# Masks turned on TensorE from SBUF, halo scores on 128 partitions, halo norm and item 0 reordered in the experts' stage

## The diff under test

`prepare` now loads the operands of heads 0 and 1, turns mask and low scores with TensorE straight from SBUF with a selecting matrix, expands head 0's mask, and copies it into the operand rows. Halo scores fill 128 partitions (4 key chunks x 32 rows) in place of 32 x 2048; V's bias is added in `attend`. The halo's maximum goes over partitions by two small matmuls, its products with V form four column groups issued together in the last head, and are folded by one matmul; the row sum comes from V's column of ones. The halo norm runs in `ffn` during items 0 and 1. In `ffn` the first chunk's turn is split into halves, item 0's gate and up products stand ahead of routing, the router's bias is added on VectorE, and the first two `down` splits follow the routing's exponent. Two inputs of `prepare` share memory with `gu_w` and `xin`, whose loads come one head later.

The diff, cut to its core:

```diff
+def load_masks(sp, qa, em, h, c, landed):
+    for kc in range(KCH):
+        at = c * P // 2 + kc * HD
+        sp.dma_start(qa[2 * HD:3 * HD, h % 2, kc, c * CHUNK:(c + 1) * CHUNK], em[at:at + HD, h % EMS]).then_inc(landed, 16)
...
+for u in range(4):
+    sp.wait_ge(parts_stored[u], 16 * (NU // 4))
+for h in range(2):
+    load_operands(sp, scr, qa, ka, h, 0, max_in[h])
+for h in range(2):
+    load_operands(sp, scr, qa, ka, h, P // 2, exp_in[h])
...
-sp.wait_ge(out_stored, 16 * 3)
-for u in range(4):
-    sp.wait_ge(parts_stored[u], 16 * (NU // 4))
+sp.wait_ge(expanded, 1)
+for c in range(QCH):
+    load_masks(sp, qa, em, 0, c, mask_at[0][c])
...
-for j in range(KT):
-    pool.wait_ge(v_packed, j // 2 + 1)
-    values = v[:, :, j, 0:HD]
-    nc.gpsimd.tensor_tensor(values, values, bv_all[:].rearrange("p (h d) -> p h d", h=HEADS), ALU.add).then_inc(v_biased, 1)
-pool.wait_ge(v_biased, 2 + KT)
...
-for c in range(KCH):
-    act.wait_ge(scores_ready, c + 1)
-    nc.scalar.activation(hs[:, c * CHUNK:(c + 1) * CHUNK], ps_qk[0:HROWS, c], ACT.Copy, scale=1.0 / SCORE_UNIT).then_inc(scores_copied, 1)
-act.wait_ge(scores_copied, KCH)
+act.wait_ge(scores_ready, 1)
+nc.scalar.activation(hs[:], ps_qk[:, 0], ACT.Copy, scale=1.0 / SCORE_UNIT).then_inc(scores_copied, 1)
+act.wait_ge(scores_copied, 1)
+act.wait_ge(v_packed, KT // 2)
...
-dve.wait_ge(low_masked, 1)
-dve.wait_ge(masks_ready, 1)
+dve.wait_ge(mt_ready, 1)
+nc.vector.tensor_copy(mt[:].rearrange("p n b -> p (n b)"), mask_at_ps).then_inc(mt_done, 1)
+dve.wait_ge(mt_done, 1)
+nc.vector.tensor_copy(em[:, 0].rearrange("p (b t) -> p b t", t=BLK),
+                      mt[:, 0].unsqueeze(2).to_broadcast([P, CB, BLK])).then_inc(expanded, 1)
+dve.wait_ge(low_ready, 1)
+nc.vector.tensor_scalar(low_t[:].rearrange("p n b -> p (n b)"), low_at_ps, SCORE_UNIT / MASK_K, None, ALU.mult).then_inc(low_turned, 1)
+dve.wait_ge(low_turned, 1)
+dve.wait_ge(expanded, 1)
...
-def halo_score(m):
-    c, oh = divmod(m, HALVES)
-    if m == 0:
-        pe.wait_ge(halo_bd_ready, HALVES)
-        pe.wait_ge(x_ready, NU)
-    mm = nc.tensor.matmul(ps_qk[0:HROWS, c], halo_bd[:, oh].rearrange("p t h -> p (t h)"),
-                          full_k[:, oh, c * CHUNK:(c + 1) * CHUNK], start=(oh == 0), stop=(oh == HALVES - 1))
-    if oh == HALVES - 1:
-        mm.then_inc(scores_ready, 1)
+def halo_scores():
+    pe.wait_ge(halo_bd_ready, HALVES)
+    pe.wait_ge(x_ready, NU)
+    for oh in range(HALVES):
+        for c in range(KCH):
+            last = nc.tensor.matmul(ps_qk[c * HROWS:(c + 1) * HROWS, 0], halo_bd[:, oh].rearrange("p t h -> p (t h)"),
+                                    full_k[:, oh, c * CHUNK:(c + 1) * CHUNK], start=(oh == 0), stop=(oh == HALVES - 1))
+    last.then_inc(scores_ready, 1)
+def own_blocks(dst, src, rows):
+    per = NBLK // SEG
+    placed = dst.rearrange("p (n s q) -> p n s q", n=HEADS, q=per)
+    half = P // 2
+    for c in range(QCH):
+        for q in range(per):
+            last = nc.tensor.matmul(placed[c * half:(c + 1) * half, :, :, q], src[:, q * NBLK:(q + 1) * NBLK],
+                                    rows[:, c * HROWS:(c + 1) * HROWS], start=True, stop=True)
+    return last
...
+halo_scores()
+pe.wait_ge(v_packed, KT // 2)
+pe.wait_ge(masks_ready, 1)
+own_blocks(mask_at_ps, maskb, chosen).then_inc(mt_ready, 1)
+pe.wait_ge(low_masked, 1)
+own_blocks(low_at_ps, low, small[:, C_SEL:C_SEL + P // 2]).then_inc(low_ready, 1)
...
@@ attend @@
+HALO_MASK, HALO_MAX, GATHER_AT, SPREAD_AT = (4 * TILES + r for r in (1, 7, 12, 18))
+HALO_EXP_AT, TURN_AT = (5 * TILES + r for r in (10, 28))
+HALO_V, HALO_COPY, HALO_FOLD, HALO_HEADS, HALO_TOKEN, HALO_VAR = (ALL + r for r in (2, 6, 8, 9, 12, 13))
...
-sp.dma_start(mask_in[:], scr["mask"].rearrange("n q k -> q n k")).then_inc(mask_read, 16)
...
-load_max(0)
-sp.dma_start(low_in[:], scr["lowm"].rearrange("n q k -> q n k")).then_inc(low_read, 16)
...
+for j in range(KT):
+    values = v[:, :, j, 0:HD]
+    nc.gpsimd.tensor_tensor(values, values, bv_all[:].rearrange("p (h d) -> p h d", h=HEADS), ALU.add).then_inc(v_biased, 1)
...
-PART = SEQ // HALO_PARTS
-def halo_mask(i):
-    if i == 0:
-        dve.wait_ge(rows_in, 16 * (3 * HALO + 1))
-    hs3 = hs[:, i * PART:(i + 1) * PART].rearrange("p (b t) -> p b t", t=BLK)
-    blocks = slice(i * PART // BLK, (i + 1) * PART // BLK)
-    nc.vector.scalar_tensor_tensor(hs3, hmask[:, blocks].unsqueeze(2).to_broadcast([HROWS, PART // BLK, BLK]), MASK_K, hs3,
-                                   ALU.mult, ALU.add).then_inc(chain, 1)
-def halo_max(i):
-    steps[0] += 1
-    dve.wait_ge(chain, steps[0])
-    step_(nc.vector.reduce_max(hmx[:, i:i + 1], hs[:, i * PART:(i + 1) * PART], AX_X))
...
+def halo_mask():
+    dve.wait_ge(rows_in, 16 * (KCH * HALO + HALO + 2))
+    step_(nc.vector.scalar_tensor_tensor(hs[:].rearrange("p (b t) -> p b t", t=BLK),
+                                         hmask[:].unsqueeze(2).to_broadcast([P, CHUNK // BLK, BLK]), MASK_K,
+                                         hs[:].rearrange("p (b t) -> p b t", t=BLK), ALU.mult, ALU.add))
+def halo_max():
+    nc.vector.reduce_max(hmx[:], hs[:], AX_X).then_inc(halo_part_max, 1)
...
-def halo_product(r):
-    k = r - HALO_V
-    if k == 0:
-        wait_s1(S1["halo", 0])
-    if 0 <= k < KT:
-        nc.tensor.matmul(halo_o, ptr[:, k * HROWS:(k + 1) * HROWS], v[:, :, k, 0:HD], start=(k == 0), stop=False)
-    if k == KT:
-        nc.tensor.matmul(halo_o, plt[:], v[0:NBLK, :, KT, 0:HD], start=False, stop=True).then_inc(out_ready, 1)
+def halo_products():
+    wait_s1(S1["halo"])
+    pe.wait_ge(s1_free, S1["turn"] + 1)
+    for i in range(KT // 4):
+        for g in range(4):
+            k = 4 * i + g
+            at = k % (CHUNK // P) * P + k // (CHUNK // P) * HROWS
+            nc.tensor.matmul(halo_o[g * HROWS:(g + 1) * HROWS], ptr[:, at:at + HROWS], v[:, :, k, 0:USED],
+                             start=(i == 0), stop=(i == KT // 4 - 1 and g > 0))
+    nc.tensor.matmul(halo_o[0:HROWS], plt[:], v[0:NBLK, :, KT, 0:USED], start=False, stop=True).then_inc(out_ready, 1)
+def halo_fold():
+    pe.wait_ge(out_copied, 1)
+    nc.tensor.matmul(halo_f, sums[:], ho[:], start=True, stop=True).then_inc(out_summed, 1)
...
@@ ffn @@
+def first_turn():
+    act.wait_ge(turned, 1)
+    nc.scalar.activation(x_hi[:, 0, 0, TAPS - 1:], gu[:, 1, 0], ACT.Copy).then_inc(hi_half, 1)
+    act.wait_ge(xt_half, 1)
+    nc.scalar.activation(x_hi[:, 0, 1, TAPS - 1:], gu[:, 1, 1], ACT.Copy).then_inc(x_hi_ready, 1)
...
+if ch == 0 and e == 0:
+    front_exp(0)
+    for i in range(DOWN_AHEAD):
+        split_down(i)
...
-for i in range(DOWN_AHEAD):
-    split_down(i)
-front_turn(0, 0, True, 0, 0)
-front_exp(0)
+nc.scalar.activation(hstd[:, 0:1], hmv[:, 1:2], ACT.Sqrt, bias=eps[0:HALO, 0:1]).then_inc(halo_std, 1)
+first_turn()
...
+def first_x():
+    dve.wait_ge(turned, 2)
+    nc.vector.tensor_copy(xT[:, 0, 1, TAPS - 1:], gu[:, 1, 1]).then_inc(xt_half, 1)
+    dve.wait_ge(hi_half, 1)
+    nc.vector.tensor_copy(xT[:, 0, 0, TAPS - 1:], gu[:, 1, 0]).then_inc(xt_ready, 1)
+    dve.wait_ge(xt_half, 1)
+    dve.wait_ge(xt_ready, 1)
+    nc.vector.tensor_tensor(x_lo[:, 0, 0, TAPS - 1:], xT[:, 0, 0, TAPS - 1:], x_hi[:, 0, 0, TAPS - 1:], ALU.subtract)
+    dve.wait_ge(x_hi_ready, 1)
+    nc.vector.tensor_tensor(x_lo[:, 0, 1, TAPS - 1:], xT[:, 0, 1, TAPS - 1:], x_hi[:, 0, 1, TAPS - 1:], ALU.subtract).then_inc(x_lo_ready, 1)
+def halo_ln():
+    dve.wait_ge(halo_std, 1)
+    nc.vector.reciprocal(hstd[:, 1:2], hstd[:, 0:1]).then_inc(halo_seq, 1)
+    dve.wait_ge(halo_seq, 1)
+    nc.vector.tensor_scalar(xh[:], xh[:], hmv[:, 0:1], hstd[:, 1:2], ALU.subtract, ALU.mult).then_inc(halo_norm, 1)
+def halo_columns():
+    dve.wait_ge(halo_turned, 1)
+    nc.vector.tensor_copy(xT[:, 0, :, 0:HALO], haloed).then_inc(halo_seq, 1)
+    nc.vector.tensor_copy(x_hi[:, 0, :, 0:HALO], haloed).then_inc(halo_seq, 1)
+    dve.wait_ge(halo_seq, 3)
+    nc.vector.tensor_tensor(x_lo[:, 0, :, 0:HALO], xT[:, 0, :, 0:HALO], x_hi[:, 0, :, 0:HALO], ALU.subtract).then_inc(halo_x_ready, 1)
...
+if ch == 0 and e == 0:
+    dve.wait_ge(route_ready, 1)
+    front_c(0, routed)
+    front_d(0, 0, 0)
+if ch == 0 and e == 1:
+    halo_columns()
...
+if ch == 0 and e == 0:
+    for a, ready in ((0, hi_half), (1, x_hi_ready)):
+        pe.wait_ge(ready, 1)
+        for dst, which in ((g, 0), (u, 1)):
+            nc.tensor.matmul(dst, gu_hi[:, 0, which, half[a]], x_hi[:, 0, a, now:], start=(a == 0), stop=False)
+            nc.tensor.matmul(dst, gu_lo[:, 0, which, half[a]], x_hi[:, 0, a, now:], start=False, stop=False)
+    pe.wait_ge(x_lo_ready, 1)
+    for dst, which in ((g, 0), (u, 1)):
+        for a in range(HALVES):
+            last = nc.tensor.matmul(dst, gu_hi[:, 0, which, half[a]], x_lo[:, 0, a, now:], start=False, stop=(a == HALVES - 1))
...
+if ch == 0 and e == 0:
+    pe.wait_ge(router_in, 16 * 2)
+    front_route(0, 0, routed).then_inc(route_ready, 1)
+if ch == 0 and e == 1:
+    halo_turn()
```

(170 more changed lines are left out.)

252 lines of the change are left out of this document (115 added, 137 removed).

## The computation

```python
# per sequence of 2048 tokens, 16 heads of 16; n = 64 blocks of 32 tokens
low = einsum('bnd,bmd->bnm', Qh, Kh) * SCALE          # scores of block means
row_max = low.max(-1); norm = low - row_max + band * 5000
hi_mask = norm >= (256th largest of norm, per head)    # 64 x 64 mask per head
hi = scores of the chosen block pairs, max_vals = their maximum per token
out = (softmax-like sum over chosen blocks + 32 * exp(low - row_max - 1e4 * hi_mask) @ Vh) / den
x = layernorm(x + out)
# experts on each token
combine = top-2 of softmax(x @ router_w + router_bias)
routed = combine[15] * x + sum_e combine[e] * (silu(x @ gate[e]) * (x @ up[e])) @ down[e]   # 15 experts
gate = causal convolution over 3 tokens; shared = silu(gate) * (x @ shared_up) @ shared_down
x = layernorm(x + shared + routed)
```

## The kernel as it stood

| | us |
|---|---|
| median of 3 runs (668.16 to 693.87) | 673.76 |
| profiled execution | 672.48 |
| its span (slowest core; others from 657.4) | 670.6 |
| TensorE, VectorE, ScalarE, GpSimd busy | 586.8, 506.6, 404.9, 166.9 |
| 111.4 to 124.0 us: TensorE busy, granted clock | 4.39, 0.56 |
| 200 to 333 us: TensorE, VectorE, ScalarE busy (of 133) | 126.65, 123.32, 112.06 |
| 504.4 to 520.0 us: TensorE busy, granted clock | 7.74, 0.53 |

### One profiled run, no edit

One profiled execution on the slowest core, in us unless ns is written; L12 is line 12 of the kernel. 1 busy time (PEld: TensorE's weight loads), 2 busy tenths in 40 slices (PEclk: granted clock), 3 DMA queues, 4 the chain that ended last, 5 costly groups with the idle time before them and its releaser, 6 DMA issues. The chain is left out here.

```text
span 670.6 us, 12410 instructions; the slowest of 8 cores (657.4 to 670.6 us)
## 1 busy us (share of the span) xinstructions
PE 586.8 (88%) x4645; PEld 235.8 (35%) x4645; DVE 506.6 (76%) x851; ACT 404.9 (60%) x785; POOL 166.9 (25%) x228
## 2 busy tenths in 40 slices
PE   3657865789997999999999999999984999899993
PEld 1422531212232223222233323233324456556552
DVE  2678773598998799999988998998103686777655
ACT  0323211006987689889888898998684688524221
POOL 6422331020122012211122012110002477523321
PEclk9777797557999799999989999999995899999998
DMA  8131103561439644553324432522004000000000
GB/s 240 44 105 53 48 0 66 92 87 28 73 55 199 163 80 86 114 82 72 63 53 81 75 57 54 83 46 41 9 1 157 1 1 1 0 1 33 1 1 31
DMA packets 34753, 41.54 MB, mean 62 GB/s; under 512 B 11652, under 2 KB 25222, under 8 KB 34566
## 3 DMA queue, kind: packets, MB, share of 16 engines
q1 hardware_dynamic: 33686, 39.40, 28.2%
q10 hardware_dynamic: 1008, 1.36, 0.8%
HBM read 31.67 MB, written 4.85 MB: 54 GB/s over the span
## 5 line engine op out<-in xcount | busy, mean ns | idle before, releaser
L885 DVE TENSOR_REDUCE mx<-s 128x1 f32<-128x1024 f32 x256 | 298.1, 1217 | 21.7 <-PE s L1023 19.9
L848 ACT ACTIVATE pt<-s 128x512 f32<-128x512 f32 x512 | 273.2, 598 | 47.7 <-PE s L1039 44.6
L1023 PE MATMUL s<-ka,qa 64*128 64x512 f16 x512 | 171.1, 412 | 4.3 <-DVE mx L885 3.2
L1039 PE MATMUL s<-qa,ka 64*128 64x512 f16 x512 | 162.8, 391 | 8.4 <-issue 6.0
L1065 PE MATMUL acc<-pt,v 128*32 128x256 f32 x2048 | 166.6, 398 | 0.7
L1065 PEld LDWEIGHTS acc<-pt,v 128*32 128x32 f32 x2048 | 41.1, 108 | 103.8 <-ACT pt L848 57.0
L1039 PEld LDWEIGHTS s<-qa,ka 64*128 64x128 f16 x512 | 36.2, 93 | 113.4 <-ACT pt L848 80.7
L776 POOL TENSOR_TENSOR mb<-mfull,down 128x8 f16<-128x8 f32 x16 | 3.2, 202 | 233.2 <-DVE mfull L889 233.2
L1332 ACT ACTIVATE sg<-gu 128x512 f32<-128x512 f32 x32 | 19.1, 596 | 62.6 <-PE gu L1565 62.5
L1276 POOL TENSOR_TENSOR h_lo<-hh,h_hi 128x512 f16<-128x512 f32 x32 | 37.2, 1165 | 68.0 <-ACT h_hi L1320 68.0
L1465 DVE SCALAR_TENSOR_TENSOR ysum<-yd,comb,ysum 128x256 f32<-128x256 f32 x120 | 49.7, 476 | 1.1 <-PE yd L1589 1.0
(11 more groups left out here) (251 smaller groups left out, 665.4 us busy)
## 6 DMA issues: line engine op xcount, KB each, us to landing
qa<-s_q SPq DMA_DIRECT2D x96, 128.0 KB, 3.8
ka<-s_k SPq DMA_DIRECT2D x96, 64.0 KB, 3.9
qa<-em SPq DMA_DIRECT2D x256, 16.0 KB, 1.8
xt<-in_xt SPq DMA_DIRECT2D x4, 512.0 KB, 9.5
s_k<-parts SPq DMA_DIRECT2D x8, 256.0 KB, 3.2
gu_w<-in_gate SPq DMA_DIRECT2D x1, 1920.0 KB, 10.4
gu_w<-in_up SPq DMA_DIRECT2D x1, 1920.0 KB, 9.3
down_w<-in_down SPq DMA_DIRECT2D x1, 1920.0 KB, 7.3
```

The costliest lines, as they stand in the source:

```text
L848: nc.scalar.activation(pt[:, tile % PTS], s2[:, entry % RINGS], ACT.Exp, scale=1.0 / SCORE_UNIT).then_inc(s2_free, 1)
L885: nc.vector.reduce_max(mx[:, h % TINY, tq, half:half + 1], s1[:, entry % 2].rearrange("p a k -> p (a k)"), AX_X).then_inc(s1_free, 1)
L1023: mm = nc.tensor.matmul(s1[:, entry % 2, w % 2], qa[0:ROWS, h % 2, kc, tq * P:(tq + 1) * P], ka[0:ROWS, h % 2, kc * CHUNK:(kc + 1) * CHUNK ...
L1039: nc.tensor.matmul(s2[:, entry % RINGS], ka[ROWS:P, h % 2, k * P:(k + 1) * P], qa[ROWS:P, h % 2, k // 4, c * CHUNK:(c + 1) * CHUNK], start ...
```

## Timing with the edit

Change in run time: -3.5%.

| | before | after |
|---|---|---|
| median, us | 671.89 | 648.55 |
| profiled execution, us | 672.48 | 647.11 |
| its span (slowest core), us | 670.6 | 645.3 |

The ratio is 0.9652, with a 95% interval of 0.9611 to 0.9692: 3.5% faster.

What follows compares the result with a forecast made beforehand. Bounds: TensorE idle at attention's start, VectorE pacing attention, TensorE feeding ScalarE slowly in the last head and at the experts' start. 9 + 4 + 4.5 + 1.6 + 3 = 22 us, from 672 to 650 us, range 642 to 660.

Steps and rivals of the forecast that it cites:

- Handover: From the written mask (106.2 us) to attention's first product (124.16): first product near 115, about 9 us saved, all on the path.
- Attention: VectorE paces attention: eight maskings and eight maxima become one of each, and one turn replaces four; 4 us saved.
- Last head: Attention's last head: ScalarE's 6.9 us of waits for halo products become about 2.7 us in four column groups; 4.5 us saved.
- Halo norm out of attention: End of attention: `att` ends at 502.35 but the halo norm holds the stage until 503.95; 1.6 us saved.
- Experts' start: First gate product some 6 us sooner, less table load (1.28) and routing between items 0 and 1 (2 to 4); 3 us net.
- The strongest way to the other side: VectorE's savings become TensorE waits, halo lump stalls ScalarE, routing cancels item 0's gain; 664 us; within 2% 0.11, slower 0.01.

## Looking back

### Why the prediction was right, and where a step was not

The forecast was 650 us (642 to 660), from five terms that save 22 us; 648.55 was measured. The medians of the program's stages over the cores fell by 25.8 us in sum.

- **Handover, 9 us forecast: right.** The main cause of the outcome is the shorter way from the written mask to attention's first product, 18.15 to 8.75 us, 9.4 of the 25.8 us. The mask is turned on TensorE from SBUF and no longer stored to HBM and loaded in turned order, and the operand loads of the first two heads are issued ahead of the stage. Both were needed: with the mask sent through HBM again it is 14.75 us, with the operand loads of the first two heads back at the stage's start 15.15. Before, these loads were hidden behind the mask's way; with that short, left late they cost 6.4 us. The forecast named the mask's way and the halo scores' earlier end, and not the loads that the diff moves ahead. How much the earlier end was worth is not shown by a run; before, the second stage opened 0.4 us behind the halo scores' copy on every core, 5.4 us after the mask's instruction, and only then was the mask loaded.
- **Attention, 4 us forecast from fewer maskings and maxima on VectorE: the size was nearly right (5.35), the reason was not.** That step took VectorE's time as path time. With the whole 6.4 us of those operations added again, attention grew by 3.0 us (2.4 to 4.2 by the spread of like runs), so VectorE's time is about half on the path. The heads that held them got only 0.8 us shorter (88.9 to 88.1), since the halo's new exponent and turn lie there too; the heads that held the four turns of the halo's exponents got 6.2 us shorter (86.4 to 80.2). The forecast gave the turns no price of their own, and no run undid them alone, so their share is read from these times. That 4 came near 5.35 is partly luck.
- **Last head, 4.5 us forecast from four column groups for the halo's products with V: right.** Measured 4.2. With the 16 products in one group (a quarter of TensorE's output columns) they took 7.59 in place of 2.08 us and the stretch grew from 33.2 to 38.8. The Trainium skill, in TensorEngine Tiling (Array Packing), section Theoretical Speedup, gives up to 4x for a dimension of at most 32; by these rows it is 3.6x.
- **Halo norm out of attention, 1.6 us forecast: right**, 5.5 to 3.9 us from the last exponent to the next stage's first addition.
- **Experts' start, 3 us net forecast: right as a balance, by luck.** The forecast's own parts (6 us sooner, less 1.28 us for loading ScalarE's table for the root, less 2 to 4 us for the routing between the first two items) give 0.7 to 2.7 us and not 3. Both sides came out larger. The first silu comes 8.6 us sooner (20.9 to 12.3), the table load included. From there to the last silu it takes 136.35 in place of 130.75, so 5.6 us are given back. 7.5 us are lost by item 3 (9.2 to 16.8 us after the first silu), and 2.0 won back later, most of it at the second chunk's routing (7.3 to 5.8 us between two silus), which no run took apart. Before, VectorE routed while TensorE computed item 0 (its long part from 521.1 to 525.2 us); now it routes while items 1 and 2 wait. With that part moved behind item 1's product, item 3 was on time and item 4 came 9.5 us after it; first to last silu took 138.5 us. The hole moved with VectorE's routing, so the routing makes it, and another order does not take it away.
- **Not forecast: 2.25 us in the search.** V's bias moved out of the stage in which VectorE searches. With it moved back the search took 59.5 us, as before (59.4), in place of 57.15. Beside one of GpSimd's additions of this bias, a one-column step of VectorE on SBUF took about 0.5 us where it takes 0.16 alone.

The strongest way to the other side, at 664 us, supposed that freed VectorE time turns into waits and that the moved routing gives back what item 0 gains. Both happened in part: half of the first, 5.6 of 8.6 us of the second. The turns and the search filled the gap, so it is partly luck that the total came so near to 650.

Left open: what lengthens the first chunk's routing itself. Its long part took 4.1 us before and 7.7 us after (490.4 to 498.1), the same operations. On core 2 the 3.6 us lie in four places only: a comparison (0.22 to 0.71), the scans (0.45 to 1.85), a product (0.22 to 1.07) and a scaling (0.19 to 1.05). At each a GpSimd operation was in flight, a weight split or a part of item 0's product, which fits the search's finding, but no run took them away.

### What to carry to other kernels

Where a first product waits for two things that run side by side, price them together: here with one of the two left as it was, 14.75 or 15.15 of 18.15 us stayed, and with both changed 8.75. Ask too what holds the stage itself open. Work on an engine that is 93% busy (VectorE, 123.32 of 133 us) is not 93% on the path; a few added operations measure the share, and the time from head to head shows which part paid. Reordering a stage's start pays only as far as the engine that now comes late has room in the items behind.

### What the runs showed of the hardware

- GpSimd's operations in SBUF hold up VectorE's operations with two SBUF inputs and not those with one in PSUM. In the search of the kernel before, a 128x1 step with two SBUF inputs took 158 ns alone and up to 1128 ns when a GpSimd operation was in flight, by all cores; the step with a PSUM input stayed at 217 to 220, also in the 49 cases with one in flight. With V's bias additions beside the search, each held-up step took about 0.5 us, and 14 additions of about 0.7 us fell into it: it was 2.3 us longer. The Trainium skill says in GPSIMD Engine Reference, section Specifications, that GpSimd's SBUF interfaces are shared with VectorE, with contention for VectorE's operations in a 2-port perf mode or with two SBUF inputs. For two SBUF inputs, the traces agree. The changed kernel's routing shows it as well: four scans of 16 columns (two SBUF inputs) took 1.85 us beside GpSimd's splits, 0.45 us before. There a scaling with a single SBUF input (128x60) went from 0.19 to 1.05 us too, while the search's 128x1 steps with a single one stayed at 152 to 156 ns; which mode it ran in, the trace does not tell. Rows on tile `rank` of the changed kernel, ns least, median, greatest:

```profile
L1472 DVE TENSOR_TENSOR_SCAN rank<-eq x8: 162/168/1109, 492.8 to 550.1; 128x16 f32<-128x16 f32 x8
```

- A load of 1920 KB of expert weights took 9.3 to 12.8 us to land in attention (core 2, both kernels, two loads each), with DMA at up to 359 GB/s. In both kernels the longest time between two maxima falls 11 to 15 us after one of these loads is issued, 6.1 us before and 4.5 us after on core 2, where 1.14 us is usual. That the small copies of operand rows are late behind the load is read from the timeline and wasn't tried.
